# A mixture-of-experts first pass with later down products, new engine orders and weights by a tangent

### What does this kernel compute?

```python
def _L0_ffn_ref(x, gate_w, wg, wu, wd, swg, swu, swd):
    xf = x.reshape(-1, H)
    logits = xf @ gate_w.T
    scores = softmax(logits)
    topw, topi = top_k(scores, 2)
    topw = topw / (topw.sum(-1, keepdims=True) + 1e-20)
    ...
    y = einsum('te,eth->th', wdense, eo)            # eo: output of every expert
    shared = silu(xf @ swg) * (xf @ swu) @ swd      # inner width 352
    return y + shared
x = x + tanh(g_ffn[0]) * _L0_ffn_ref(layernorm(x), ...)
```

### Which lines change?

On TensorE the down products of tiles 1 and 2 of a group move behind the up products of tiles 0 and 1 of the next group, and the transposes and the logits of the next group move one tile later. ScalarE, VectorE and TensorE get new orders; among them VectorE's `moments(g + 2)` goes from the middle of a group to its end, and ScalarE's `x_upper` and `y_copy` go between the tiles. The weights of the two picks were 1/(1+e) and e/(1+e), with e the exponential of the difference d of the two logits, by a power on GpSimd and a reciprocal on VectorE. They become (1 - t)/2 and (1 + t)/2 with t = tanh(d/2), by an ACTIVATE on ScalarE and two operations on VectorE; half the gate is prepared once, in `hg`.

```diff
@@ -961,20 +959,24 @@
                     ranks(0)
                     for g in range(NG):
                         s = g % 2
+                        up(g, s, 0)
+                        if g >= 1:
+                            down(g - 1, 1)
                         if g + 1 < NG:
                             x_transposes(g + 1, 1 - s)
-                        up(g, s, 0)
+                        up(g, s, 1)
+                        if g >= 1:
+                            down(g - 1, 2)
                         if g + 1 < NG:
                             logits(g + 1, 1 - s)
-                        up(g, s, 1)
+                        up(g, s, 2)
                         if g >= 1:
                             y_back(g - 1)
                         down(g, 0)
                         if g + 1 < NG:
                             ranks(g + 1)
-                        up(g, s, 2)
-                        down(g, 1)
-                        down(g, 2)
+                    down(NG - 1, 1)
+                    down(NG - 1, 2)
                     y_back(NG - 1)
 
                     def tile_x(t, q, i):
@@ -1095,6 +1097,13 @@
                         if g >= 1:
                             act.wait_ge(yb_done, g)
                         act.activation(ysb[:, :], psY[:, :], ACT.Copy, scale=gates[:, 2:3]).then_inc(y_ready, 1)
+
+                    def second_weight(g):
+
+                        act.wait_ge(dm_ready, g + 1)
+                        if g >= 1:
+                            act.wait_ge(w_ready, g)
+                        act.activation(ew2[:, :], dm[:, :], ACT.Tanh, scale=0.5).then_inc(e2_ready, 1)
 
                     def expert_upper(e):
 
@@ -1122,15 +1131,21 @@
                     i.then_inc(sdn_h, 1)
                     apply(1, 1)
                     copy_rows(1, 1)
+                    second_weight(0)
                     for g in range(NG):
                         s = g % 2
+                        silu(g, 0)
+                        if g + 1 < NG:
+                            x_upper(g + 1, 1 - s)
+                        upper(g, 0)
+                        silu(g, 1)
                         if g >= 1:
                             y_copy(g - 1)
+                        upper(g, 1)
+                        silu(g, 2)
                         if g + 1 < NG:
-                            x_upper(g + 1, 1 - s)
-                        for j in range(ST):
-                            silu(g, j)
-                            upper(g, j)
+                            second_weight(g + 1)
+                        upper(g, 2)
                         if g + 2 < NG:
                             apply(g + 2, s)
                             copy_rows(g + 2, s)
...
@@ -1230,12 +1244,6 @@
                         k = pool.tensor_copy(hx[:, i, :], zeros[:, 0:GT])
                     k.then_inc(hx_zero, 1)
 
-                    def second_exp(g):
-                        pool.wait_ge(dm_ready, g + 1)
-                        if g >= 1:
-                            pool.wait_ge(w_ready, g)
-                        pool.tensor_tensor(ew2[:, :], ebase[:, :], dm[:, :], ALU.pow).then_inc(e2_ready, 1)
-
                     def scatter(g, s):
                         pool.wait_ge(xc_ready, g + 1)
                         pool.wait_ge(idx_ready, g + 1)
@@ -1248,12 +1256,9 @@
                                     in_=xnw[:, s, c, b, :], in_offset=None).then_inc(scattered[s], 16)
 
                     fold_pool(pool, 1, 1, ln, lnB)
-                    second_exp(0)
                     scatter(0, 0)
                     for g in range(NG):
                         s = g % 2
-                        if g + 1 < NG:
-                            second_exp(g + 1)
                         if g + 2 < NG:
                             fold_pool(pool, g + 2, s, ln, lnB)
                         if g + 1 < NG:
@@ -1336,14 +1341,12 @@
 
                     def weights(g, s):
                         v.wait_ge(e2_ready, g + 1)
-                        v.tensor_scalar(den[:, :], ew2[:, :], 1e-20, 1.0, ALU.add, ALU.add).then_inc(wstep, 1)
-                        v.wait_ge(wstep, 2 * g + 1)
-                        v.reciprocal(rd[:, :], den[:, :]).then_inc(wstep, 1)
-                        v.wait_ge(wstep, 2 * g + 2)
                         v.wait_ge(normed, g + 1)
-                        v.tensor_scalar(xnw[:, s, 0, :, D], rd[:, :], gates[:, 2:3], None, ALU.mult)
-                        v.scalar_tensor_tensor(out=xnw[:, s, 1, :, D], in0=rd[:, :], scalar=gates[:, 2:3],
-                                               in1=ew2[:, :], op0=ALU.mult, op1=ALU.mult).then_inc(w_ready, 1)
+                        if g == 0:
+                            v.wait_ge(wstep, 2)
+                        v.tensor_scalar(xnw[:, s, 0, :, D], ew2[:, :], hg[:, 1:2], hg[:, 0:1], ALU.mult, ALU.add)
+                        v.tensor_scalar(xnw[:, s, 1, :, D], ew2[:, :], hg[:, 0:1], hg[:, 0:1], ALU.mult, ALU.add)\
+                         .then_inc(w_ready, 1)
 
                     def mul(g, j):
                         n, m = ST * g + j, rows[j]
@@ -1445,6 +1448,8 @@
                     v.tensor_copy(tile_f[:, :], tile_i[:, :])
                     v.tensor_scalar(row_f[:, :], tile_i[:, :], float(TT), None, ALU.mult)
                     v.memset(kk[:, GB * E:], 0.0).then_inc(consts_f, 1)
+                    v.tensor_scalar(hg[:, 0:1], gates[:, 2:3], 0.5, None, ALU.mult).then_inc(wstep, 1)
+                    v.tensor_scalar(hg[:, 1:2], gates[:, 2:3], -0.5, None, ALU.mult).then_inc(wstep, 1)
                     moments(1, 1)
                     for j in range(ST):
                         cols = slice(j * P, j * P + rows[j])
@@ -1463,27 +1468,27 @@
                     weights(0, 0)
                     for g in range(NG):
                         s = g % 2
+                        mul(g, 0)
                         if g + 1 < NG:
                             x_lower(g + 1, 1 - s)
                         else:
                             table()
-                        mul(g, 0)
+                        lower(g, 0)
+                        mul(g, 1)
                         if g + 1 < NG:
                             pick(g + 1)
+                        lower(g, 1)
+                        if g + 1 < NG:
                             masks(g + 1)
-                        lower(g, 0)
-                        mul(g, 1)
-                        if g + 2 < NG:
-                            moments(g + 2, s)
-                        if g + 1 < NG:
-                            weights(g + 1, 1 - s)
-                        lower(g, 1)
+                        mul(g, 2)
+                        lower(g, 2)
                         if g >= 1:
                             add_y(g - 1)
                         if g + 1 < NG:
+                            weights(g + 1, 1 - s)
                             places(g + 1)
-                        mul(g, 2)
-                        lower(g, 2)
+                        if g + 2 < NG:
+                            moments(g + 2, s)
                         if g < E:
                             expert_lower(g)
                     add_y(NG - 1)
```

More of the change, by code:

```diff
@@ L685, in flamingo_gated @@
             one = sb(st, "b_one", [P, P], BF16)
-            ebase = sb(st, "b_ebase", [P, GB])
             zeros = sb(st, "b_zeros", [P, TC * RW])
@@ L709, in flamingo_gated @@
             ew2 = sb(st, "b_ew2", [P, GB])
-            den = sb(st, "b_den", [P, GB])
-            rd = sb(st, "b_rd", [P, GB])
+            hg = sb(st, "b_hg", [P, 2])
             sg = sb(st, "b_sg", [P, 2, GT])
@@ L1212, in _ @@
                     pool.iota(tile_i[:, :], pattern=[[1, TILES]], base=0, channel_multiplier=0).then_inc(consts_i, 1)
-                    pool.memset(ebase[:, :], math.e)
                     pool.memset(ones_f[:, :], 1.0).then_inc(tri_step, 1)
```

### What did one profiled run look like?

How to read it: one execution, slowest core, us unless ns; L and a number is a source line. 1 busy time by engine, 2 the same in 40 slices (tenths; PEclk the granted TensorE clock), 3 DMA queues, 4 the chain that set the end, 5 groups by cost and what they waited for, 6 DMA issues and landing times. The chain is left out here.

```text
span 1564.8 us, 22872 instructions
## 1 busy us (share of the span) xinstructions
PE 1112.1 (71%) x5986; PEld 847.7 (54%) x5986; DVE 1064.1 (68%) x3176; ACT 729.6 (47%) x1473; POOL 762.6 (49%) x760
## 2 busy tenths in 40 slices
PE   6875776776788876256766667776666886499997
PEld 4654554654566654135555545555555664377776
DVE  5976667565566664255676667777666877588886
ACT  4644454443777775022323233333222332488886
POOL 2216566664222223766677777777777653211110
PEclk9987788787999998567888888888888998699999
DMA  4463010103232332212111211111112100000000
GB/s 111 130 142 82 29 37 31 38 31 100 82 97 94 101 101 69 27 22 32 24 29 21 30 22 28 20 26 20 28 18 30 15 9 0 1 21 21 20 20 28
DMA packets 134436, 69.90 MB, mean 45 GB/s; under 512 B 63416, under 2 KB 120544, under 8 KB 134368
## 3 DMA queue, kind: packets, MB, share of 16 engines
q1 hardware_dynamic: 111840, 52.27, 13.1%
q0 software_dynamic: 22528, 16.86, 6.2%
HBM read 38.52 MB, written 25.51 MB: 41 GB/s over the span
## 5 line engine op out<-in xcount | busy, mean ns | idle before, releaser
L2159 POOL DMA_INDIRECT X<-routed_out,homes x128 | 201.3, 1572 | 46.1 <-issue 36.7
L231 DVE TENSOR_SCALAR c_n<-c_y,c_ln_mean,c_ln_rstd 128x128 f32<-128x128 f32 x192 | 107.7, 641 | 119.7 <-POOL c_ln_rstd L290 119.7
L1865 PE MATMUL c_psP<-ident,c_pn 128*128 128x128 f32 (+1 forms) x320 | 56.9, 318 | 162.7 <-POOL c_pn L2170 162.7
L1245 POOL DMA_INDIRECT routed_rows<-b_xnw,b_slots x128 | 125.5, 980 | 69.7 <-issue 62.8
L1865 PEld LDWEIGHTS c_psP<-ident,c_pn 128*128 128x128 f32 (+1 forms) x320 | 41.3, 158 | 187.2 <-issue 126.4
L1266 POOL TENSOR_TENSOR b_hl<-b_hf,b_hh 128x512 fp32r<-128x512 f32 x40 | 50.8, 1271 | 178.2 <-ACT b_hh L1171 178.2
L2170 POOL TENSOR_TENSOR c_pn<-c_pr,c_iv 128x616 f32<-128x616 f32 x64 | 83.2, 1300 | 78.7 <-issue 72.8
L1876 PE MATMUL c_psO<-c_pT,c_vp 128*128 128x128 f32 (+1 forms) x640 | 95.0, 301 | 9.6 <-ACT c_pT L2064 9.6
L1876 PEld LDWEIGHTS c_psO<-c_pT,c_vp 128*128 128x128 f32 (+1 forms) x640 | 88.1, 213 | 24.5 <-ACT c_pT L2064 16.9
L2061 ACT ACTIVATE c_pT<-c_psP 128x512 f32<-128x512 f32 x64 | 38.1, 595 | 130.0 <-PE c_psP L1865 130.0
L2032 ACT ACTIVATE c_kT<-c_bB,c_cols 128x308 f32<-128x308 f32 x16 | 8.3, 518 | 176.2 <-PE c_bB L1836 176.2
(11 more groups left out here) (383 smaller groups left out, 3619.5 us busy)
## 6 DMA issues: line engine op xcount, KB each, us to landing
b_xt<-routed_rows SPq DMA_DIRECT2D x40, 258.0 KB, 2.6
routed_out<-b_yw SPq DMA_DIRECT2D x40, 256.0 KB, 2.0
X<-in_x SPq DMA_DIRECT2D x16, 256.0 KB, 3.0
out_x<-X SPq DMA_DIRECT2D x16, 256.0 KB, 2.3
ctxs<-in_ctx SPq DMA_DIRECT2D x16, 154.0 KB
mski<-in_mask_BxS_if SPq DMA_DIRECT2D x16, 154.0 KB, 4.1
ctxv<-in_ctx SPq DMA_DIRECT2D x16, 154.0 KB
c_ctxs<-in_ctx SPq DMA_DIRECT2D x16, 154.0 KB
```

The source lines that it names most:

```text
L231: i = v.tensor_scalar(dst(b), src(b), mean[:, slot, b:b + 1], rstd_t[:, slot, b:b + 1], ALU.subtract, ALU.mult)
L1245: pool.indirect_dma_start(out=xs, out_offset=bass.IndirectOffsetOnAxis(ap=slots[:, c, g * GB + b:g * GB + b + 1], axis=0), in_=xnw[:, s, c ...
L1865: i = pe.transpose(psP[0:chunk[c], k, (c % 4) * P:(c % 4 + 1) * P], pf[:, c * P:c * P + chunk[c]], ident[:, :])
L2159: pool.indirect_dma_start(out=X[:, b, :], out_offset=None, in_=ys, in_offset=bass.IndirectOffsetOnAxis(ap=homes[:, c, b:b + 1], axis=0), c ...
```

### How fast was the old version?

| | us |
|---|---|
| median of 3 runs | 1566.06 (1564.1 to 1566.18) |
| profiled execution, its own time | 1566.6 |
| its span | 1564.8 |
| PE busy | 1112.1 (71%) |
| DVE busy | 1064.1 (68%) |
| POOL busy | 762.6 (49%) |
| ACT busy | 729.6 (47%) |

### What did the forecast say?

No engine was taken to fill a turn of the expert stage's first pass; a new loop through VectorE, GpSimd and ScalarE bounds it. Before 1566, loop +8 and clock +12 gave 1586 us, range 1566 to 1608.

### Faster or slower?

The edit cost 0.82% of the run time.

| | before | after |
|---|---|---|
| median | 1565.08 us (1563.83 to 1566.18, 4 runs) | 1577.39 us (1575.99 to 1580.54, 4 runs) |
| ratio | | 1.0082, 95% interval 1.0064 to 1.0100 |
| profiled execution, its own time | 1566.6 us | 1575.99 us |
| its span | 1564.8 us | 1574.2 us |

The account below looks back on a forecast made before the run.

Parts of the forecast that it names:

- The loop: Expert stage's first pass: late moments feed same turn's normalisation; turn 17.2 us with expert weights, 15.8 without; +8 us over fourteen.
- The parts that the prediction lists up to mul 0: Variance's end to power's end 1.6 us, ScalarE's normalising, row copy, rounding 3.4, Silu 0.60, VectorE's subtraction about 1.
- its 11.1 us: VectorE's run from mul to places, almost without waiting: busy time, less what is removed, with gaps; about 11 us.
- The gains: GpSimd loses about 1 us, VectorE about 0.4 us a group; later down products, later y copy, earlier x_upper cut VectorE's waits.
- The clock: TensorE waits some 6 us for normalised rows; if its clock falls, products ahead of pick slow: 0.9 us a turn, +12 us.
- The sum: Whole kernel: 1566 + 8 (loop) + 12 (clock) = 1586 us; slower 0.77.
- The other side: First pass: removed waits outweigh the loop, expert rounding hides, clock holds; turn 15 us, 1552 us; faster 0.15.

### Why was the prediction right?

The kernel after is slower, 1577.39 against 1565.08 us, ratio 1.0082 (1.0064 to 1.0100), and the forecast was slower, 1586 us. The main cause is the place of VectorE's moments. At the end of a turn (one pass of the loop over the groups) they close a loop: variance, GpSimd's normalisation, ScalarE's apply, row copy and rounding of an expert's weights, mul 0 (VectorE's first product of the next turn), and through the whole of VectorE's turn back to the next variance. With the moments put back to the middle of the turn, and all else as changed, the kernel took 1533.85 us: their place alone costs 43.5 us, more than the whole loss of 12.3 us. Of these, about 9.9 us at most are the low clock of TensorE, which the loop leaves idle once a turn: with that gap filled and the moments late the kernel still took 1567.50 us.

- The loop. The prediction put 6.1 us from the variance to mul 0 and 11.1 us from there to the next variance, 17.2 us with an expert's weights. The trace has 6.09 and 11.0 us, 17.08 in that turn. In-order queues and durations of single instructions were enough for this term, but two steps of the working are loose. The parts that the prediction lists up to mul 0 (1.6, 3.4, 0.60 and about 1 us) add up to 6.6 us in a row; 6.1 comes out because Silu and VectorE's subtraction run side by side, as they do in the trace (249.19 and 249.20 us). And its 11.1 us is VectorE's busy time of 11.52 us in a stretch of 16 less 0.4, which holds the subtraction that the 6.1 us hold too; in the trace VectorE is busy 9.70 of the 11.0 us, and 1.3 us of idle time make up the rest. That these two cancel is luck.
- The gains. The prediction said that later down products, the later y copy and the earlier x_upper let VectorE run from mul to places almost without waiting. It does: in a turn with an expert's weights the only other wait that the trace lists is 0.70 us. What these orders and the tangent are worth shows once the loop is open: 1533.85 against 1565.89 us before, ratio 0.9792 (0.9776 to 0.9809). The tangent made alone in the kernel before gains 11.0 us (1554.89 us). The good parts were hidden under the loop.
- The clock. The prediction took 0.9 us a turn for TensorE's lower clock after its gap, 12 us in all. With the gap of 6.3 us filled by products that nothing reads, the granted clock of a turn without an expert's weights went from a mean of 0.80 to 1.00, that is from a mix of 1.2 and 2.4 GHz to 2.4 GHz throughout, and the kernel took 1567.50 us: the clock costs 9.9 us. The size was near, the spread was not: 1.6 us in a turn without an expert's weights, 0.2 us in one with them. In the latter the rounding and subtraction of the weights delay mul 0 by 1.4 us more, and the logits, late as they are, come just in time. The Trainium skill, "TensorE: Matmul & The Clock Gate", Part 1: The HAM clock gate, says that "the default state is throttled, and activity releases the throttle"; the two traces agree with the direction, 0.80 with the gap and 1.00 without.
- What the clock's 9.9 us are not. They are a cost inside the kernel after, not a fall against the kernel before: over 13 turns the mean granted clock is 0.78 before and 0.80 after, and between 140 and 380 us VectorE waited longer for TensorE's products before (16.5 us) than after (8.4 us). The kernel before may pay for the clock as well, inside its 1565 us: its turns at 0.89 take 15.1 to 15.5 us, those at 0.69 and 0.70 take 16.3 to 16.9. How much of that difference the clock makes is not shown; no run held the clock in the kernel before.
- The sum. Predicted were +8 us for the loop and +12 for the clock, +20 us; measured were +12.3, and 9.4 in the spans of the two profiled executions. The fourteen turns that the loop links, counted from the first mul 0 to the fifteenth, take 227.6 us before (131.14 to 358.75), 239.1 after (129.36 to 368.41) and 229.3 with the gap filled (133.10 to 362.43). So the loop, net of the gains, comes to +1.7 us, not +8, and the clock to +9.7. The loop's term was too large on both sides: fourteen turns of 16.0 us make 224.0 before, but the first turn took 19.9 us there, in which VectorE waited 4.75 us for a power that stood behind eight transfers on GpSimd, and the tangent took that wait away; and after, with the gap filled, the turns are about 0.2 us shorter each than 17.2 and 15.8. Another 2.0 us come off outside these turns, 1.8 of them because the first mul 0 starts earlier; as that start lies between 129.4 and 133.1 us in the profiled executions of the six kernels, this need not come from the change. So the direction, the time and the mechanism were forecast rightly; of the two terms the clock's was near, and the loop's net term was not.
- The other side. The forecast's way to a faster kernel, a turn of 15 us with the loop outweighed, did not come about; but a turn of 13.77 us came with the moments in the middle.

The parts do not add up one by one. The moments moved late in the kernel before, without the other parts, cost 53.6 us (1619.52 us), more than the 43.5 that they cost in the changed kernel: with the power still on GpSimd the later scatters hold it back, and in a turn of its timeline VectorE waits another 1.44 us for it.

Could the tangent itself have cost ScalarE more than its 0.19 us? The Trainium skill, "ScalarE: Activation LUTs", Table sets: the hidden batching unit, lists functions by the set of tables that they need and charges a reload when the set changes; it lists the tangent in two sets and does not list Silu. By that a reload around each tangent was possible. The traces show none: the kernels before and after hold four table loads of 1.28 us each, and in this pass a single one, ahead of the first Silu, at 129.14 us before and 125.23 after. Between the turns there is none (timeline of ScalarE, after, with the first tangent and one inside a turn):

```profile
125.03 0.19 ACT L1106 ACTIVATE b_ew<-b_dm 128x4 f32<-128x4 f32 x1
125.23 1.28 ACT L1086 ACT_TABLE_LOAD   x1
...
253.57 0.60 ACT L1086 ACTIVATE b_sg<-b_psG 96x512 f32<-96x512 f32 x1 [0.18 <-PE b_psG L932]
...
254.06 0.19 ACT L1106 ACTIVATE b_ew<-b_dm 128x4 f32<-128x4 f32 x1
```

### What carries over to other kernels?

An order of instructions on one engine is also a loop through the others: before a step goes to the end of a turn, follow its result through every engine until it comes back, and add up that chain; here 6.1 us of it met 11.0 us of busy VectorE in series. Put the start of such a chain as early in the turn as its inputs allow, and keep small steps off a queue that issues long series of transfers (here one behind eight transfers made VectorE wait 4.75 us). When a bundle of changes loses, undo one part at a time: here one moved step turned a loss of 12.3 us into a gain of 32.0.

### What did the runs show of the hardware that was not expected?

Useless work on TensorE made a kernel faster by 9.9 us, because it kept the granted clock up into the products that followed: 1.00 in the turns without an expert's weights and a mean of 0.96 in those with them, where it was 0.80. GpSimd's power over 128x4 numbers took 1.01 us in the kernel before and 1.54 us in most turns of the kernel with the tangent alone, with the same operands; what else ran beside it differs, but no run was made to find the cause, and spans on GpSimd are rough.
